# Other instruction orders on GpSimd, ScalarE, VectorE and TensorE in the attention stage of an attention and mixture-of-experts kernel

### Which function is being tuned?

```python
def attention(x, context, Wq, Wk, Wv, Wo, bo):        # x: 16 x 128 x 128, 8 heads of 64
    q, k, v = heads(x @ Wq), heads(context @ Wk), heads(context @ Wv)
    attn = softmax(einsum('bhnd,bhmd->bhnm', q, k) * 64 ** -0.5)
    return merge(einsum('bhnm,bhmd->bhnd', attn, v)) @ Wo + bo

def ffn(x, gate, W1, b1, W2, b2):                     # 16 experts, top 3
    raw_gate = softmax(x @ gate)
    _, topk_idx = top_k(raw_gate, 3)
    gate_topk = one_hot(topk_idx).sum(2) * raw_gate
    gate_topk = gate_topk / sum(abs(gate_topk))
    hidden = relu(einsum('btd,edh->bteh', x, W1) + b1)
    return einsum('bte,bted->btd', gate_topk, einsum('bteh,ehd->bted', hidden, W2) + b2)

x = x + attention(layernorm(x), ctx, Wq, Wk, Wv, Wo, bo)
x = x + ffn(layernorm(x), gate, W1, b1, W2, b2)
```

### What does the change do?

In the steps with i < 16 GpSimd does `rstd2` first and the copies and `list_rows` behind it; before, `rstd2` stood behind the wait for the slots and gates. ScalarE copies the transposed probabilities and `xcT` first, then does the gates' exponential (one step later than before), and copies `xrow` behind the second half of the exponentials instead of ahead of the first. VectorE takes both maxima before `xn2`, and does the seven routing operations (`route`) of the batch before between the two halves of the probabilities' normalisation, where they stood at the end of the step. TensorE does the counts behind the projection of v instead of ahead of the output projection. The last steps (i of 16 and more) keep an order close to that of before.

```diff
--- before.py
+++ after.py
@@ -344,6 +344,10 @@
 
             return is_step(i, B) or is_step(i, B + 1)
 
+        def steady(i):
+
+            return not isinstance(i, int) or i < B
+
         def is_tile(s):
             return not isinstance(s, int) or 0 <= s < TILES
 
@@ -482,27 +486,44 @@
 
             def step(i, p):
                 q = 1 - p
-                if live(i - 3):
-
+
+                def keep_x1():
+                    b = i - 2
+                    pool.wait_ge(x1_done, b + 1)
+                    nc.gpsimd.tensor_copy(x1[:, bass.ds(b, 1), :], x1_now[p][:, None, :]).then_inc(x1_kept, 1)
+
+                def dests():
                     b = i - 3
                     if live(b - 2):
                         pool.wait_ge(listed[q], 8 * TOP_K * (b - q))
                     nc.gpsimd.tensor_copy(xrow[q][:, :, DEST:DEST + 1].bitcast(I32),
                                           dest_i[:, bass.ds(b, 1), :].rearrange("p a k -> p k a")).then_inc(dest_ready, 1)
-                if live(i - 2):
-                    b = i - 2
-                    pool.wait_ge(x1_done, b + 1)
-                    nc.gpsimd.tensor_copy(x1[:, bass.ds(b, 1), :], x1_now[p][:, None, :]).then_inc(x1_kept, 1)
-                if draining(i):
-                    wait_rows(i)
-                    list_rows(q)
-                elif live(i - 3) and not is_step(i, B + 2):
-                    wait_rows(i)
-                if live(i - 1):
+
+                def rstds():
                     b = i - 1
                     pool.wait_ge(ve2_done, b + 1)
                     nc.gpsimd.tensor_tensor(rstd2[1 - p][:, :], ve2[1 - p][:, :], neg_half[:, 0:1],
                                             ALU.pow).then_inc(rstd2_done, 1)
+
+                if steady(i):
+
+                    if live(i - 1):
+                        rstds()
+                    if live(i - 3):
+                        dests()
+                        wait_rows(i)
+                    if live(i - 2):
+                        keep_x1()
+                else:
+                    if live(i - 3):
+                        dests()
+                    if live(i - 2):
+                        keep_x1()
+                    if draining(i):
+                        wait_rows(i)
+                        list_rows(q)
+                    if live(i - 1):
+                        rstds()
                 if is_step(i, B + 2):
 
                     pool.wait_ge(fill_at_ready, 1)
@@ -568,18 +589,32 @@
                     act.wait_ge(filling_ready, 2)
                     act.dma_start(lists[SPARE:SPARE + IDLE * P, :].rearrange("(t p) r -> p t r", p=P),
                                   filling[:, E:E + IDLE, :]).then_inc(spare_in, 16)
+                def gates_exp():
+                    act.wait_ge(below_ready, i - 2)
+                    nc.scalar.activation(e_top[1 - p][:, :], below[1 - p][:, :], ACT.Exp,
+                                         accum_out=e_sum[1 - p][:, :]).then_inc(e_ready, 1)
+
+                def rows():
+                    b, q = i - 3, 1 - p
+                    act.wait_ge(xn2_ready, b + 1)
+                    if live(b - 2):
+                        act.wait_ge(listed[q], 8 * TOP_K * (b - q))
+                    nc.scalar.copy(xrow[q][:, :, 0:D], xn2[q][:, None, :].to_broadcast([P, TOP_K, D])).then_inc(xrow_ready, 1)
+
+                if live(i - 3) and not steady(i):
+                    gates_exp()
                 if live(i - 1):
                     act.wait_ge(t_pA, i)
                     nc.scalar.copy(probT[1 - p][:, 0, :, :], q_ps[:, :, :]).then_inc(pTA_ready, 1)
                     act.wait_ge(t_pB, i)
                     nc.scalar.copy(probT[1 - p][:, 1, :, :], k_ps[:, :, :]).then_inc(pTB_ready, 1)
+                if live(i - 1) and live(i + 1):
+                    bring_xcT(i + 1, 1 - p)
                 if live(i - 3):
-
-                    b, q = i - 3, 1 - p
-                    act.wait_ge(xn2_ready, b + 1)
-                    if live(b - 2):
-                        act.wait_ge(listed[q], 8 * TOP_K * (b - q))
-                    nc.scalar.copy(xrow[q][:, :, 0:D], xn2[q][:, None, :].to_broadcast([P, TOP_K, D])).then_inc(xrow_ready, 1)
+                    if steady(i):
+                        gates_exp()
+                    else:
+                        rows()
                 if live(i):
                     exps(i, p, 0, nmaxA_ready, expA_ready)
                 if live(i - 2):
@@ -587,15 +622,12 @@
                     nc.scalar.copy(xn2T[p][:, :], t_ps[:, 0:N]).then_inc(xn2T_ready, 1)
                 if live(i):
                     exps(i, p, 1, nmaxB_ready, expB_ready)
+                if live(i - 3) and steady(i):
+                    rows()
                 if live(i + 1):
                     bring_q(i + 1, 1 - p)
                     bring_k(i + 1, 1 - p)
                     bring_v(i + 1, 1 - p)
-                if live(i - 2):
-                    act.wait_ge(below_ready, i - 1)
-                    nc.scalar.activation(e_top[p][:, :], below[p][:, :], ACT.Exp, accum_out=e_sum[p][:, :]).then_inc(e_ready, 1)
-                if live(i + 2):
-                    bring_xcT(i + 2, p)
 
 
             act.wait_ge(t_c0, 1)
@@ -680,6 +712,25 @@
                 nc.vector.tensor_scalar(xrow[r][:, :, GATE], e_top[r][:, :], e_inv[r][:, :], None,
                                         ALU.mult).then_inc(gates_ready, 1)
 
+            def route(i, p):
+
+                if live(i - 2):
+                    dve.wait_ge(topf_done, i - 1)
+                    nc.vector.tensor_tensor(chosen[p][:, :, :], top_f[p][:, :, None].to_broadcast([P, TOP_K, E]),
+                                            expert_f[:, None, :].to_broadcast([P, TOP_K, E]), ALU.is_equal).then_inc(chosen_done, 1)
+                if live(i - 3) and not draining(i):
+                    places_chosen(i, 1 - p)
+                if live(i - 2):
+                    dve.wait_ge(chosen_done, i - 1)
+                    with nc.allow_low_precision(reason="zeros and ones"):
+                        nc.vector.tensor_reduce(mask[p][:, :], chosen[p][:, :, :].rearrange("p k e -> p e k"), AX_X,
+                                                ALU.add).then_inc(mask_done, 1)
+                if live(i - 3) and not draining(i):
+                    rows_slots(i, 1 - p)
+                if live(i - 2):
+                    dve.wait_ge(mask_done, i - 1)
+                    nc.vector.tensor_tensor(earlier[1 - p][:, :], earlier[p][:, :], mask[p][:, :], ALU.add).then_inc(earlier_done, 1)
+
             def step(i, p):
                 if is_step(i, 1):
                     dve.wait_ge(xbo_ready, NG)
@@ -700,23 +751,23 @@
                     rows_slots(i, q)
                 if live(i):
                     maxima(i, p, 0)
+                    negate_maxima(i, p, 0, nmaxA_ready)
+                    maxima(i, p, 1)
                 if live(i - 2):
 
                     dve.wait_ge(rstd2_done, i - 1)
                     nc.vector.tensor_scalar(xn2[p][:, :], x1_now[p][:, :], mv2[p][:, 0:1], rstd2[p][:, :],
                                             ALU.subtract, ALU.mult).then_inc(xn2_ready, 1)
                 if live(i):
-                    negate_maxima(i, p, 0, nmaxA_ready)
-                    maxima(i, p, 1)
+                    negate_maxima(i, p, 1, nmaxB_ready)
                 if live(i + 2):
                     normalise1(i + 2, p)
-                if live(i):
-                    negate_maxima(i, p, 1, nmaxB_ready)
                 if live(i - 1):
                     dve.wait_ge(t_o, i)
                     nc.vector.tensor_copy(oT[q][:, :, :], oT_ps[:, :, :]).then_inc(oT_ready, 1)
                 if live(i):
                     normalise_probs(i, p, 0, expA_ready, probA_ready)
+                    route(i - 1, q)
                     normalise_probs(i, p, 1, expB_ready, probB_ready)
 
                 if live(i - 1):
@@ -765,23 +816,8 @@
                 if live(i - 1):
                     dve.wait_ge(mv2_done, b + 1)
                     nc.vector.tensor_scalar(ve2[q][:, :], mv2[q][:, 1:2], LN_EPS, None, ALU.add).then_inc(ve2_done, 1)
...
+                if not steady(i + 1):
+                    route(i, p)
                 if is_step(i, B + 1):
 
                     dve.wait_ge(earlier_done, B)
@@ -948,9 +984,8 @@
 
                     pe.wait_ge(xn2T_ready, i - 1)
                     nc.tensor.matmul(o_ps[:, 0:E], xn2T[p][:, :], gate_sb[:, :], start=True, stop=True).then_inc(t_lg, 1)
-                if live(i - 3) and not draining(i):
+                if is_step(i, B + 2):
                     count(i, q, o_ps[:, E:2 * E])
-                if is_step(i, B + 2):
 
                     nc.tensor.matmul(o_ps[:, 2 * E:3 * E], ones[:, :], earlier[p][:, :], start=True, stop=True)
                     pe.wait_ge(repeated, 1)
@@ -965,6 +1000,8 @@
                     last.then_inc(t_wo, 1)
                 if live(i + 1):
```

(2 more changed lines are left out.)

### What does the profiler show before the change?

The page is one execution under the profiler, slowest core; times in us unless marked ns, Lnnn a source line. Parts: engine busy times, 40 slices in busy tenths (PEclk is TensorE's granted clock), DMA queues, the critical chain, the costliest instruction groups (busy, mean ns, idle before and its releaser), DMA issues.

```text
span 275.7 us, 6822 instructions
## 1 busy us (share of the span) xinstructions
PE 211.4 (77%) x1750; PEld 180.7 (66%) x1751; DVE 175.2 (64%) x671; ACT 160.7 (58%) x610; POOL 163.3 (59%) x259
## 2 busy tenths in 40 slices
PE   2956999999999999999773219989989989983000
PEld 1735778887888788888652008979969969972000
DVE  1776788878888888888864704545545646542076
ACT  2372799878888889888721105656747656653000
POOL 2498110566555555666558712888888888888300
PEclk9999799999999999999955558999999999998555
DMA  7620598222222222401001424432432332111295
GB/s 228 175 74 5 147 369 220 67 64 75 67 75 68 67 77 61 120 29 33 19 29 41 182 70 117 115 98 88 123 100 87 106 105 86 48 48 48 75 399 165
DMA packets 32002, 28.75 MB, mean 104 GB/s; under 512 B 4208, under 2 KB 29424, under 8 KB 31600
## 3 DMA queue, kind: packets, MB, share of 16 engines
q1 hardware_dynamic: 24816, 17.12, 21.8%
q0 software_dynamic: 3728, 8.46, 8.4%
q10 hardware_dynamic: 3440, 2.97, 3.4%
HBM read 17.97 MB, written 10.57 MB: 103 GB/s over the span
## 4 chain that ended last, share of the span: by engine, by line
PE 33%; DVE 20%; ACT 16%; issue 11%; POOL 10%; DMA 6%; SPq 1%; DVEq 1%; POOLq 1%; ACTq 0%
ACT prob L560 13%; PE s_ps L1008 10%; PE k_ps L1015 5%; PE q_ps L1015 5%; DVE x L857 4%; POOL lists L473 3%; PE v_ps L1020 3%; PE oT_ps L1020 2%; POOL xbo L456 2%; POOL rstd L504 2%; DVE nmax L655 2%; DMA x_sb<-in_x 2%; DMA prod_sb<-results 2%; PE t_ps L1001 1%; PE o_ps L1001 1%
## 5 line engine op out<-in xcount | busy, mean ns | idle before, releaser
L531 POOL DMA_INDIRECT results<-yg,to_row x64 | 62.9, 982 | 11.1 <-issue 10.9
L560 ACT ACTIVATE prob<-s_ps,nmax 128x128 f32<-128x128 f32 x128 | 45.6, 381 | 19.9 <-DVE nmax L655 19.9
L473 POOL DMA_INDIRECT lists<-xrow,slot x48 | 48.2, 1004 | 13.0 <-issue 13.0
L620 ACT ACTIVATE yg<-y_sb,xt 128x128 f32<-128x128 f32 x64 | 25.7, 402 | 27.5 <-DVE y_sb L843 25.7
L1008 PE MATMUL s_ps<-w_sb,hidT 128*128 x256 | 39.6, 277 | 1.5 <-ACT hidT L623 1.4
L504 POOL TENSOR_TENSOR rstd<-ve,neg_half 128x1 f32<-128x1 f32 x16 | 9.1, 566 | 48.1 <-DVE xrow L680 31.6
L843 DVE TENSOR_TENSOR y_sb<-s_ps,b_sb 128x128 f32<-128x128 f32 x64 | 18.7, 292 | 29.6 <-PE s_ps L1008 29.6
L1008 PEld LDWEIGHTS s_ps<-w_sb,hidT 128*128 128x128 f32 x256 | 33.6, 191 | 2.4 <-issue 2.4
L560 ACT ACTIVATION_READ_ACCUMULATOR prob<-s_ps,nmax 128x1 f32 x128 | 28.1, 220 | 0.0
L651 DVE TENSOR_REDUCE smax<-s_ps 128x4 f32<-128x512 f32 x32 | 24.3, 760 | 5.0 <-POOL xbo L456 2.4
L796 DVE TENSOR_TENSOR prob<-prob,rsum 128x512 f32<-128x512 f32 x32 | 23.5, 735 | 1.1
(11 more groups left out here) (139 smaller groups left out, 517.8 us busy)
## 6 DMA issues: line engine op xcount, KB each, us to landing
xt<-lists SPq DMA_DIRECT2D x64, 65.0 KB, 1.8
w_sb<-in_L_ffn_W SPq DMA_DIRECT2D x32, 128.0 KB
b_sb<-in_L_ffn_b SPq DMA_DIRECT2D x1, 2048.0 KB, 7.8
prod_sb<-results SPq DMA_DIRECT2D x4, 384.0 KB, 6.4
prod_sb<-results ACTq DMA_DIRECT2D x4, 384.0 KB, 7.4
lists<-filling ACTq DMA_DIRECT2D x1, 1040.0 KB, 10.5
b_sb<-in_L_ffn_b SPq DMA_DIRECT2D x1, 1024.0 KB, 10.7
results<-yg,to_row POOLq DMA_INDIRECT x64, 2.3
```

The costliest lines, as they stand in the source:

```text
L473: pool.indirect_dma_start(lists, bass.IndirectOffsetOnAxis(ap=slot[q][:, k:k + 1], axis=0), xrow[q][:, k, :], None).then_inc(listed[q], 16)
L531: pool.indirect_dma_start(results, bass.IndirectOffsetOnAxis(ap=to_row[k][:, :], axis=0), yg[k][:, :], None).then_inc(y_out[k], 16)
L560: last = nc.scalar.activation(prob[p][:, g, c, :], s_ps[g][:, c, :], ACT.Exp, bias=nmax[p][:, g, c:c + 1], scale=SCALE, accum_out=psum_row ...
L620: nc.scalar.activation(yg[k][:, :], y_sb[k % 2][:, :], ACT.Copy, scale=xt[k][:, GATE:GATE + 1]).then_inc(yg_ready, 1)
```

### How long did it take before?

| What | us |
|---|---|
| Time, median of 3 runs | 276.75 |
| Profiled execution, its span | 275.7 |
| Busy in the span: PE, DVE, ACT, POOL | 211.4, 175.2, 160.7, 163.3 |
| Busy in the 20 us from 75 to 95: PE, DVE, ACT, POOL | 18.86, 16.73, 16.88, 11.13 |
| One normalisation of a half of the probabilities, L796, on DVE | 0.69 |
| Its reciprocal, L794; a negated maximum, L655; `xn1`, L645; `xn2`, L706 | 0.18; 0.16; 0.36; 0.35 |
| One indirect DMA of `list_rows`, L473, on POOL, mean | 1.004 |
| `list_rows` of the last four batches begin at | 141.34, 145.51, 150.17, 155.84 |
| The attention stage's last indirect DMA ends at | 159.3 |

### Faster or slower?

The kernel now needs 2.3% more time.

The changed kernel takes 283.29 us (median of 4 runs, 283.2 to 283.54) against 276.59 us for the kernel before on the same chip: a ratio of 1.0231, with a 95% interval of 1.0205 to 1.0256. It is slower by 6.7 us. The profiled execution has a span of 281.6 us, against 275.7.

What follows compares the result with a forecast made beforehand. The prediction took a loop through GpSimd of about 7.9 us to bound the steady steps, and GpSimd's lists the end: 276.75 + 1.9 + 1.8 = 280.4 us; it forecast 280.2 us, range 276.0 to 283.5.

Steps and rivals of the forecast that it cites:

- TensorE's wait of 0.4 us for the copied probabilities: TensorE, ahead of the weighted values in steady steps: the change removes this wait; without a new one a step falls to 7.4 us.
- The size of the loop: Gates through GpSimd to xn2 4.95 us, xn2 to next gates 2.9: about 7.9 against 7.73 before, +1.9 us over eleven steps.
- The tail: GpSimd's lists of the last four batches: the list before them ends about 2 us later, adding about 1.8 us.
- the other orders: Earlier copies of probabilities and first maxima negated at once remove 0.4 us a step; ScalarE's longer path roughly cancels the latter.
- The strongest way to the other side: GpSimd's chain half a microsecond shorter undisturbed, TensorE's 7.4 us setting the step: 274 us; faster by over 0.3%: 0.17.

### Why the kernel is slower, and what of the prediction held

**The main cause.** The change puts `rstd2` behind the three indirect DMAs on GpSimd and the routing between the halves of the softmax on VectorE. That closes a loop through one step: the gates that VectorE computes for the rows, copy of x1, three DMAs, `rstd2`, `xn2`, copy of the weighted values (oT), first normalisation, routing, gates. It takes 8.23 us in the trace, and the steady steps last 8.25 us on average instead of 7.79. From the weighted values of batch 4 to the end of the last list's DMA the profiled execution loses 7.1 us (104.0 to 111.1). With `rstd2` moved ahead of the third DMA alone, the changed kernel falls from 283.3 to 274.8 us, 0.85% below the kernel before. With the second maxima and the negation of the first moved behind `xn2`, and so about 0.75 us more of VectorE's work inside the loop, it rises to 293.1 us, with steps of 9.02 us. The rival account, that the new orders of ScalarE and TensorE set the step, had 282 to 284 us for the first of these two and 283 to 287 us for the second.

**The direction and the mechanism: held.** The prediction said that TensorE's wait of 0.4 us for the copied probabilities would go and that a wait for `xn2` would take its place, because the loop is longer than what TensorE needs. In the trace the first wait is gone and TensorE waits 0.65 us for `xn2` in a step. It also said that without the loop a step would fall to 7.4 us: 7.36 us in most steps of the run with `rstd2` moved, and in the first steps of the changed kernel. The closing of the loop through VectorE was right, but a second branch was not in the account: `xn2`, its transpose, the exponentials of the second half and ScalarE's copy of `xrow` take 2.84 us where VectorE's part takes 2.80. It has some 0.3 us to spare, an estimate from the trace, so it did not set the time.

**The size of the loop: the term that was mis-sized.** The prediction made it "about 7.9 us" and the cost of eleven steady steps +1.9 us. Measured are 8.23 us, and +5.6 us over the eleven steps from batch 4 to 15 (70.11 and 15.21 us before, 74.24 and 16.65 after). The step before the change was taken at 7.73 us and is 7.79 on average, with which the same sum would have given less than +1.9; and the parts up to `rstd2` add up to 4.93 us, where 4.95 was written. Term by term:

| Term of the loop | Predicted, us | Measured, us |
|---|---|---|
| End of the gates to GpSimd's next instruction | 0.25 | 0.33 |
| Start of the copy of x1 to the first DMA | 0.47 | 0.88 |
| Three DMAs | 3.64 | 3.60 |
| `rstd2` to `xn2` | 0.57 | 0.62 |
| `xn2` to the end of the gates | 2.9 | 2.80 |
| Sum | 7.83 | 8.23 |

The step that failed is the second: the copy of x1 was taken at 0.28 us plus an issue gap of 0.19, idle time that nothing in the profile ends. That length came from a step where the copy started only as the normalisation ended; one step earlier in the same trace it ran beside a normalisation and took 0.87 us. In the new order it starts in every steady step beside VectorE's second normalisation, because the routing that releases it stands directly ahead of that. It then takes 0.70 us. With that normalisation left out, the kernel took 280.6 us; the copy took 0.29 us, but the DMA still came 0.71 us after its start, so 0.17 us a step is the neighbour's doing and about 0.24 us a gap of GpSimd's own that stays unexplained. With the copy moved out of the loop, ahead of the wait for the gates, and a 128x1 addition in its place, the kernel also took 280.6 us, with 0.68 or 0.78 us from the addition to the DMA. The error of 0.40 us in the loop is more than twice the difference of 0.17 us that the forecast rested on (7.9 against 7.73): when two bounds lie that near to each other, each term counts in full.

The kernel before shows the same effect of the neighbour, in its timeline:

```profile
83.38 0.69 DVE L796 TENSOR_TENSOR prob<-prob,rsum 128x512 f32<-128x512 f32 x1
...
83.45 0.87 POOL L495 COPY x<-x_now 128x128 f32 x1
...
91.05 0.69 DVE L796 TENSOR_TENSOR prob<-prob,rsum 128x512 f32<-128x512 f32 x1
91.06 0.72 POOL L490 COPY xrow<-dest_i 128x3 int32 x1
```

The copy of x1 takes 0.87 us here, and 0.28 in the next step, where it starts as the normalisation ends. The copy of three integers a row lasts 0.03 us longer than the normalisation beside it; alone it takes 0.18 to 0.21 us. The Trainium skill, "SBUF — State Buffer", section "Who interferes with whom", says that a VectorE operation of two tensors that both lie in SBUF contends with GpSimd's reads. These rows agree with it.

**The tail: nearly held.** The prediction gave 1.8 us to the end of the attention stage, since the list ahead of the last four ends later and GpSimd then writes those one behind the other. From batch 15 to the last DMA it is 20.19 us against 18.67, +1.5 us. The first of the last four lists begins 2.2 us after the weighted values of batch 15 (147.34 against 145.13), where it began 0.7 us after them (141.34 against 140.66), because the list ahead of it still holds GpSimd until 146.09.

**The side terms.** The stretch up to batch 4 was 1.1 us shorter in the profiled execution, which the prediction left out. 0.8 us of it lies in the three steps from batch 1 to 4 (22.0 us against 22.8, and 22.0 to 22.1 in five more kernels with most of the new orders); the rest is within what the start of the kernel varies by. The prediction also took the other orders for worth 0.4 us a step. With the routing and GpSimd's order put back and all the others kept, the kernel took 276.4 us, only 0.25% under the kernel before, and 104.1 us from batch 4 to the last list, as before the change. In its trace the routing still stands ahead of the maxima and the first exponential waited 1.66 us. The orders yielded their 0.4 us in the one kernel that has the routing between the halves and `rstd2` ahead of the third DMA.

**The strongest way to the other side** was that GpSimd's chain would be half a microsecond shorter. From the end of the gates to `xn2` it took 5.43 us, where the terms add up to 4.93: half a microsecond longer. The time of 283.3 us lies 0.2 us inside the upper edge of the range that was given, 276.0 to 283.5 us, and 3.1 us above the value forecast, 280.2 (its terms add up to 280.4). Steady steps and tail lost 7.1 us where 3.7 were forecast. That the time still lies inside the range is owed in part to the 1.1 us ahead of batch 4, which no term stood for, and so to luck.

### What carries over to other kernels?

Before work is moved ahead of or behind another engine's results, write down the cycle that the new order closes from one step to the next, and compare its length with the step: an engine that is 58% busy set the pace here, since 3.6 us of its DMAs came to stand between two small operations on which the others wait. A short operation that releases other engines belongs ahead of long ones in the same queue, or between them. Take the length of each member of such a cycle from a row with the neighbours that it will have in the new order, and from start to start, not from its own duration.

### What did the runs show of the hardware?

GpSimd's small copies last longer beside a VectorE normalisation of 128x512 from SBUF and end 0.03 to 0.25 us behind it (0.72 or 0.77 us instead of 0.18 to 0.21 for 128x3, and 0.70 or 0.87 instead of 0.28 to 0.30 for 128x128). Their stretched length is not what they cost: with the normalisation gone, an issue gap of 0.42 us appeared behind the copy in place of one of 0.17, and only 0.17 us was saved from the copy's start to the DMA. The first instruction behind GpSimd's wait started 0.33 us behind the end of the gates where it was the copy of x1, and 0.17 us behind it where it was a 128x1 addition.
